# A fused graph and mixture-of-experts program: normalisations by groups of tiles, gate scores by rows, count transposes spread over the windows, x loads at stage ends

## The chip, the cores and the metric

The program runs on one core of a Trainium2 chip as one launch. The metric is device time in microseconds (us), the median of three runs. One further execution is taken under the hardware profiler; its rows are what the prediction reads.

## The reference, cut to what matters

Four layers follow each other, each on a normalised copy of the running rows `x` (1024 rows of 512, float32), and each added back to `x`:

```python
x = x + graph(layernorm(x), edges, weight, bias)
x = x + experts16(layernorm(x), gate_w, gate_b, w1, b1, w2, b2, gamma, beta)
x = x + sage_experts4(layernorm(x), gate_W, gate_b, Wl, bl, Wr, edges)
x = x + sampled_sets(layernorm(x), controller, f1, f2)
```

`graph` sets a 1024x1024 adjacency from the edge list, scales it by the inverse roots of the degrees and multiplies it with `x @ weight`. `experts16` scores every row against 16 experts (`scores = xf @ gate_w + gate_b`), keeps the top two, and adds their two-layer networks weighted by a softmax of the two scores. `sage_experts4` is two graph-averaging layers for each of four experts, again with the top two of four. `sampled_sets` forms groups of 16 rows, lets every (expert, set) pair pick the row with the largest controller logit of a group, and sends the result of a small network back to the picked row.

## The kernel before

The 1024 rows are eight tiles of 128 rows (t = 0 to 7). `x` stays in SBUF as `st.x`, and is also kept in DRAM as `x_dram`, into which the expert stages add their rows. The program is a row of blocks; each block is written out engine by engine, by hand, with semaphores between the engines, and all engines meet at a barrier before the next block starts. PE is the matrix engine, DVE the vector engine, ACT the scalar engine, POOL the GpSimd engine, SP the sync engine, which here only issues DMAs.

**The graph block** (`stage_graph`, lines 179 to 617). DVE normalises `x` (`norm_stats`, lines 97 to 103: eight aggregates, a copy of the variances into `var`, then `rsqrt_steps`, thirteen short steps; `norm_tile`, line 108, one instruction for a tile). PE turns each normalised tile (`turn_tile`, L169, four transposes), ACT copies it out (`take_tile`, L175). Then edge counts are built in 16 windows of 64 destination nodes: DVE writes one-hot rows (L407), PE multiplies ten of them per window into `ps_c` (L524), DVE adds the result to `exact` (`take_window`, L397), ACT makes the other one-hot factor beforehand (`low_hots`, L564 and L567). Two other jobs are laced into PE's windows. `weigh(m, c)` (L480) is one of the four steps of the projection of tile m; one follows each window. `turn_count(t)` (L492) transposes the counts of one tile in two halves, eight transposes; ACT takes the halves as signs (L585) and copies (L588) in `take_sign`, and the next `turn_count` waits for that, since there is one buffer. Behind window 12 come two turns (tiles 0, 1), behind 13 two (2, 3), behind 14 two (4, 5), behind 15 one (6); the last follows the projection of tile 4, and the projections of tiles 5 to 7 come after it. DVE joins counts and signs to `adj` tile by tile (L417, L419), takes the inverse root of the degrees (`dinv`), ACT and DVE split the projected rows in two parts (L604, L427), and PE multiplies with `adj` (L551, 16 per tile), while DVE adds each result to `x` (L435) and takes its row statistics (L79).

**The routing block** (first block of `stage_moe`, lines 727 to 909). DVE finishes the norm of all eight tiles, PE turns them, scores 512 rows at a time with the gate weights as the stationary operand (L881, into 16 partitions), ACT copies the scores (L906) and PE turns them back (L886). DVE then ranks the experts (L787 to L793), writes the gates (L813), and builds lists of rows by expert up to `rowlist` (L863). SP loads the first expert's weights, stores `xn` and `x`, stores the gates (L744), loads the second expert's `w1` and its small vectors, and waits for all of these. POOL gathers the rows of the first list (L767) when the stores are there.

**The expert block** (second block of `stage_moe`): 16 experts in a loop over gathered tiles; PE turns a gathered tile (L1043), multiplies with `w1` (L1058) and `w2` (L117), and POOL adds the rows into `x_dram`.

**The sampling inputs** (`sage_inputs`, lines 1313 to 1494). SP loads all tiles of `x` back (`load_x`, L85), DVE takes statistics (`x_stats`), finishes all norms, writes eight tiles (L108), and eight low parts (L1338); PE sums the rows of neighbours (`sum_rows`, L1210, 16 matmuls per tile, eight for each half of the sources).

**The sampling layers** (`sage_layers`) follow; at their end SP loads `x` again and DVE takes the statistics in the same block.

**The set block** (`stage_sets`, lines 1936 to 2232). DVE finishes the norms, PE turns eight tiles, scores all rows in two halves (L2124), DVE forms masks (L2046 to L2071), PE gathers by mask (L2149).

## Time and profile before

| | |
|---|---|
| median of three runs | 1178.85 us (1178.68 to 1186.28) |
| the profiled execution | 1192.72 us |
| its span, first to last instruction | 1190.9 us |
| PE busy | 1002.6 us (84%) |
| DVE busy | 619.9 us (52%) |
| ACT busy | 512.2 us (43%) |
| POOL busy | 198.8 us (17%) |
| mean granted PE clock | 0.918 of 2.4 GHz |

A share of busy time is a mean over the whole program. Since every block ends at a barrier, a block's length is set by its own last chain, and a saving inside one block moves all later blocks earlier by the same amount if that chain is shortened. The profiled execution lasted 13.9 us longer than the median.

### The profile page before, as it was taken

Reading aid. Unit: us, or ns where it says so; the run is one execution under the profiler, and the core shown is the slowest. Engines: PE = TensorE matmul, PEld = TensorE weight load, DVE = VectorE, ACT = ScalarE, POOL = GpSimd, SP = SyncE. Lnnn points to the kernel's source line nnn. Section 1 sums busy time; section 2 is a strip of 40 time slices with the busy share of each in tenths; the row PEclk is TensorE's granted clock in tenths of the full one; section 3 lists DMA queues with packets and bytes.
Section 4 is the critical chain, followed back from the end, with each engine's and each line's share of the span. In section 5 each row is a group of like instructions: output and inputs, shape, how many; then the busy total and the mean of one; then the engine's idle time right before and its main releaser. Section 6 shows DMA issues by size and latency. Waiting matters only on the chain. (4 is left out here: it accounts for less than half of the span.)

```text
span 1190.9 us, 18365 instructions
## 1 busy us (share of the span) xinstructions
PE 1002.6 (84%) x5424; PEld 778.7 (65%) x5425; DVE 619.9 (52%) x1471; ACT 512.2 (43%) x993; POOL 198.8 (17%) x257
## 2 busy tenths in 40 slices
PE   2787974889999898997097979979997999774898
PEld 1334551878898787886075758858885888662664
DVE  7784845665667575675454633333233324226535
ACT  6964601664656564564131233233233323222643
POOL 3000000222233222222000022112301320230100
PEclk9897986899999998999598989999998999896999
DMA  3002029696779999592211244434433542245221
GB/s 119 1 2 106 36 94 328 221 304 201 229 243 288 325 252 329 165 273 40 81 71 53 80 137 129 111 110 125 102 102 115 134 97 80 53 106 217 72 89 53
DMA packets 73797, 168.92 MB, mean 142 GB/s; under 512 B 7872, under 2 KB 8272, under 8 KB 73232
## 3 DMA queue, kind: packets, MB, share of 16 engines
q1 hardware_dynamic: 61040, 134.19, 33.6%
q0 software_dynamic: 12704, 34.06, 12.9%
q8 instruction: 29, 0.48, 0.2%
q14 instruction: 24, 0.20, 0.0%
HBM read 137.99 MB, written 30.24 MB: 141 GB/s over the span
## 5 line engine op out<-in xcount | busy, mean ns | idle before, releaser
L1058 PEld LDWEIGHTS ps_h<-rowsT,w_sb 128*128 128x128 f32 x1536 | 178.0, 195 | 3.5 <-issue 1.4
L1058 PE MATMUL ps_h<-rowsT,w_sb 128*128 128x128 f32 x1536 | 178.3, 278 | 1.0 <-ACT rowsT L1078 1.0
L117 PE MATMUL ps_y<-w_hl,hT_hl 128*128 128x512 f32 x576 | 148.7, 414 | 15.2 <-DVE hT_hl L1165 14.7
L117 PEld LDWEIGHTS ps_y<-w_hl,hT_hl 128*128 128x128 f32 x576 | 109.9, 196 | 47.0 <-DVE hT_hl L1165 22.5
L117 PE MATMUL ps_f<-w_hl,meanT 128*128 128x512 f32 x384 | 97.6, 406 | 2.5 <-DVEq L1766 2.5
L117 PE MATMUL ps_f<-w_hl,xnT 128*128 128x512 f32 x384 | 92.5, 390 | 0.0
L117 PEld LDWEIGHTS ps_f<-w_hl,meanT 128*128 128x128 f32 x384 | 75.1, 197 | 18.7 <-issue 2.9
L1128 DVE TENSOR_TENSOR w_hl<-w_sb,w_hl 128x1024 fp32r<-128x1024 f32 x64 | 75.4, 1220 | 14.6 <-ACT w_hl L1084 14.6
L117 PEld LDWEIGHTS ps_f<-w_hl,xnT 128*128 128x128 f32 x384 | 72.6, 189 | 15.2
L1675 ACT ACTIVATE h<-h 128x512 f32<-128x512 f32 x32 | 20.2, 632 | 133.8 <-DVE h L1778 133.8
L1102 ACT ACTIVATE hT<-ps_h,b1T 128x128 f32<-128x128 f32 x192 | 54.4, 365 | 52.7 <-PE ps_h L1058 52.4
L1084 ACT ACTIVATE w_hl<-w_sb 128x1024 fp32r<-128x1024 f32 x64 | 63.8, 1046 | 21.1 <-DMA w_sb<-in_L_ffn_w 21.0
L1842 PE MATMUL ps_g<-countT,aT 128*128 128x512 f32 x272 | 69.4, 400 | 0.0
L117 PE MATMUL ps_z<-w_hl,hT 128*128 128x512 f32 x204 | 63.3, 452 | 5.6 <-DVE hT L1801 5.6
L407 DVE TENSOR_SCALAR hot_code<-iota,ends 128x512 f16<-128x512 f16 x160 | 46.3, 349 | 25.0 <-PE ps_c L524 23.3
L1842 PEld LDWEIGHTS ps_g<-countT,aT 128*128 128x128 f32 x272 | 50.2, 189 | 11.1
L524 PE MATMUL ps_c<-hot_code,hot_lo 128*128 128x512 f16 x160 | 46.1, 433 | 8.9 <-DVE hot_code L407 5.8
L1613 POOL DMA_INDIRECT h_rows<-h_dram,index_h x21 | 27.1, 1289 | 154.8 <-POOLq L1657 141.9
L117 PEld LDWEIGHTS ps_z<-w_hl,hT 128*128 128x128 f32 x204 | 42.4, 218 | 16.0 <-DVE hT L1801 7.2
L117 PE MATMUL ps_z<-w_hl,mT 128*128 128x512 f32 x204 | 51.8, 402 | 0.0
L994 POOL COPY index<-rowlist 128x1 uint32 x24 | 11.9, 496 | 215.7 <-ACT shares L1076 215.7
L1257 DVE TENSOR_TENSOR w_hl<-x,w_hl 128x2048 fp32r<-128x2048 f32 x16 | 36.6, 2290 | 18.3 <-ACT w_hl L1251 11.1
(388 smaller groups left out, 1617.3 us busy)
## 6 DMA issues: line engine op xcount, KB each, us to landing
w_sb<-in_L_ffn_w SPq DMA_DIRECT2D x16, 2048.0 KB, 8.7
w_sb<-in_L_ffn_w SPq DMA_DIRECT2D x32, 1024.0 KB, 11.2
h_dram<-h SPq DMA_DIRECT2D x32, 257.0 KB, 3.1
x<-in_L_gnn_Wl SPq DMA_DIRECT2D x8, 1024.0 KB, 6.0
x<-in_L_gnn_Wr SPq DMA_DIRECT2D x8, 1024.0 KB, 5.5
f_sb<-in_L_ffn_f SPq DMA_DIRECT2D x2, 4096.0 KB, 14.6
count_dram<-count_rows SPq DMA_DIRECT2D x8, 512.0 KB, 2.6
affine<-in_L_ffn_b SPq DMA_DIRECT2D x16, 256.0 KB, 8.2
```

The source lines that it names most:

```text
L117: ins = pe.matmul(ps, left(a, i), right(b, i), start=start and u == 0, stop=stop and u == len(terms) - 1, **kw)
L407: dve.tensor_scalar(hot_code[:, i % G, :], iota_16[:, :], ends[:, 1, bass.ds(first + i, 1)], float(-WN * w), ALU.subtract, ALU.is_equal).t ...
L524: pe.matmul(ps_c[:, w % 2, :], low_hot(first, i), hot_code[:, i % G, :], start=i == 0, stop=True, skip_group_check=True).then_inc(slots_fr ...
L994: pool.tensor_copy(index[:, :], rowlist[:, bass.ds(following, 1)]).then_inc(index_ready, 1)
L1058: ins = pe.matmul(ps_h[:, f, :], w1_sb[:, b, c, f * P:(f + 1) * P], rowsT[:, c, :], start=c == 0, stop=c == DC - 1)
L1084: act.activation(w2_hl[:, b, 0, quarter(i), :], w2_sb[:, quarter(i), :], ACT.Copy).then_inc(w2_high, 1)
L1102: ins = act.activation(hT[:, f, :], ps_h[:, f, :], ACT.Gelu, bias=b1T[:, bass.ds(e * FC + f, 1)])
L1128: dve.tensor_tensor(w2_hl[:, b, 1, quarter(i), :], w2_sb[:, quarter(i), :], w2_hl[:, b, 0, quarter(i), :].bitcast(F32), ALU.subtract).then ...
L1257: dve.tensor_tensor(hl[:, 1, part, :], st.x[:, 0:DC, :], hl[:, 0, part, :].bitcast(F32), ALU.subtract).then_inc(ly.w_ready, 1)
L1613: pool.indirect_dma_start(out=out, out_offset=None, in_=dram, in_offset=bass.IndirectOffsetOnAxis(ap=index[:, :], axis=0)).then_inc(arrive ...
L1675: act.activation(h32[:, u % 2, 0:D], h32[:, u % 2, 0:D], ACT.Relu).then_inc(f_ready, 1)
L1842: ins = pe.matmul(ps_g[:, :], aT[:, 0, s, :], rows_of(part, s), start=s == 0 and part == 0, stop=s == TT - 1 and part == 1, skip_group_che ...
```

## The change

Six things are edited.

1. `norm_stats`, `x_stats` and `load_x` work on a range of tiles. The copy into `var` is gone; the variances are read in place.
2. In the graph block DVE norms tiles 0 to 5 while PE still mixes the last ones, into `h`, whose old content has been split by then. The routing block norms only tiles 6 and 7.
3. In the routing block the scores are made row tile by row tile with the turned rows as the stationary operand (into 128 partitions, no turn back, no ACT copy), laced between the turns; DVE ranks them in groups of 4, 2 and 2 tiles. The turn of `b1` moves behind, its copy `b1T` behind the gates.
4. SP's loads of the first expert's `w2` move behind the store of the gates, and SP's waits for the weights at the end of the block go.
5. Loads of `x` move from the head of the sampling inputs to the end of the expert block, and both there and at the end of the sampling layers SP issues the even tiles and ACT the odd ones. The sampling inputs and the set block take statistics, norms, turns and first uses by halves of four tiles; the statistics for the set block move into it.
6. In the count windows `weigh(0, c)` moves ahead of the windows, one `turn_count` follows each window from 11 on, and the last three are laced into the twelve `weigh` steps of tiles 5 to 7.

The core of the diff:

```diff
+                    if t == 3:
+                        norm_stats(dve, step, st, 0, 4)
+                    if t == 4:
+                        for u in range(4):
+                            norm_tile(dve, st, h, u)
+                    if t == 5:
+                        norm_stats(dve, step, st, 4, XN_THERE)
+                    if t == 6:
+                        for u in range(4, XN_THERE):
+                            norm_tile(dve, st, h, u)
...
                 pe.wait_ge(w_in, 32)
+                pe.wait_ge(lohi_ready, 1)
+                for c in range(DC):
+                    weigh(0, c)
...
-                    weigh(w // DC, w % DC)
                     if w >= 12:
-                        for t in ((0, 1), (2, 3), (4, 5), (6,))[w - 12]:
-                            pe.wait_ge(window_taken, 2 * t + 2)
-                            turn_count(t)
+                        pe.wait_ge(h_ready, 1)
+                    weigh(1 + w // DC, w % DC)
+                    if w >= 11:
+                        pe.wait_ge(window_taken, 2 * (w - 11) + 2)
+                        turn_count(w - 11)
...
+XN_THERE = 6
+SCORE_TILES = ((0, 4), (4, 6), (6, 8))
...
-                    for b in range(2):
-                        sp.wait_ge(w1_in[b], 16)
-                        sp.wait_ge(affine_in[b], 48)
-                        sp.wait_ge(w2_in[b], 16)
...
+                    for t in range(TT):
+                        if t == 2:
+                            pe.wait_ge(loaded, 48)
+                        if t >= 2:
+                            score_tile(t - 2)
+                        turn_tile(pe, ps_t, st, t, xn_ready, xnT_ready, xnT_turned, XN_THERE)
+                    score_tile(TT - 2)
...
+                    _, n, last = expert(act, EX // 2 - 1, 1)
+                    act.wait_ge(y_moved, (last + n + 2) * 16)
+                    load_x(act, st, 1)
...
-                norm_stats(dve, step, st)
-                for t in range(TT):
-                    norm_tile(dve, st, st.xn, t).then_inc(xn_ready, 1)
+                for first in (0, TT // 2):
+                    x_stats(dve, step, st, 2, first, first + TT // 2)
+                    norm_stats(dve, step, st, first, first + TT // 2)
+                    for t in range(first, first + TT // 2):
+                        norm_tile(dve, st, st.xn, t).then_inc(xn_ready, 1)
...
+                add_tie(0)
+                choose(0)
                 for t in range(4):
                     low(t)
-                add_tie(0)
-                choose(0)
-                low(4)
-                low(5)
                 add_tie(1)
                 take_mask(0)
                 block(0)
                 block(1)
+                low(4)
+                low(5)
                 short_mask(0)
```

Three places in the order of instructions. The first is PE in the graph block, from the last window's last count matmul (`ps_c`) on; `ps_m<-wgt,xnT` is a `weigh` step, `ps_t<-ident,exact` a `turn_count` (eight transposes), `ps_m<-h_hl,adj` the mixing. Before:

```order
L524 MATMUL ps_c<-hot_code,hot_lo 128x512
L480 MATMUL ps_m<-wgt,xnT 128x512
L492 MATMUL ps_t<-ident,exact 128x128 x8
L480 MATMUL ps_m<-wgt,xnT 128x512 x4
L492 MATMUL ps_t<-ident,exact 128x128 x8
L480 MATMUL ps_m<-wgt,xnT 128x512 x12
L551 MATMUL ps_m<-h_hl,adj 128x512 x48
```

The same place in the changed kernel:

```order
L537 MATMUL ps_c<-hot_code,hot_lo 128x512
L490 MATMUL ps_m<-wgt,xnT 128x512
L502 MATMUL ps_t<-ident,exact 128x128 x8
L490 MATMUL ps_m<-wgt,xnT 128x512 x3
L502 MATMUL ps_t<-ident,exact 128x128 x8
L490 MATMUL ps_m<-wgt,xnT 128x512 x3
L502 MATMUL ps_t<-ident,exact 128x128 x8
L490 MATMUL ps_m<-wgt,xnT 128x512 x3
L502 MATMUL ps_t<-ident,exact 128x128 x8
L490 MATMUL ps_m<-wgt,xnT 128x512 x3
L564 MATMUL ps_m<-h_hl,adj 128x512 x48
```

Sixteen `weigh` steps behind the last window have become twelve, and three turns stand among them, each with three steps between it and the next.

The second is PE in the routing block, up to the first of the two ranking products (`ps_r`); `ps_t<-ident` is the turn of a tile, `ps_q` and `ps_s` are scores, `ps_l<-ident,b_rows` is the turn of `b1`. Before:

```order
L874 MATMUL ps_l<-ident,b_rows 128x128
L169 MATMUL ps_t<-ident,xn 128x128 x16
L881 MATMUL ps_q<-xnT,gw 16x512 x4
L169 MATMUL ps_t<-ident,xn 128x128 x16
L881 MATMUL ps_q<-xnT,gw 16x512 x4
L886 MATMUL ps_s<-ident,scoreT 128x16 x8
L891 MATMUL ps_r<-both,before 128x128
```

The end of the same place in the changed kernel; ahead of these rows stand the turns of tiles 0 to 5 and the scores of tiles 0 to 3 in the same alternation, beginning with two turns:

```order
L886 MATMUL ps_s<-gw,xnT 128x16 x4
L169 MATMUL ps_t<-ident,h 128x128 x4
L886 MATMUL ps_s<-gw,xnT 128x16 x4
L169 MATMUL ps_t<-ident,h 128x128 x4
L886 MATMUL ps_s<-gw,xnT 128x16 x4
L898 MATMUL ps_l<-ident,b_rows 128x128
L886 MATMUL ps_s<-gw,xnT 128x16 x4
L903 MATMUL ps_r<-both,before 128x128
```

The scores no longer come in two lumps of 512 rows behind their turns, and the turn back of the scores is gone.

The third is SP's queue in the routing block; `w_sb` of 4x1024 is `w1`, of 4x512 a half of `w2`, `affine` the expert's small vectors. Before:

```order
L659 DMA affine<-in_L_ffn_beta 128x512
L664 DMA w_sb<-in_L_ffn_w 128x4x512 x2
L739 DMA xn_dram<-xn 128x8x512
L740 DMA x_dram<-x 128x8x512
L742 DMA x_dram<-x 128x512
L744 DMA xn_dram<-gates 128x8x16
L654 DMA w_sb<-in_L_ffn_w 128x4x1024
```

And now:

```order
L673 DMA affine<-in_L_ffn_beta 128x512
L748 DMA xn_dram<-h 128x8x512
L749 DMA x_dram<-x 128x8x512
L751 DMA x_dram<-x 128x512
L753 DMA xn_dram<-gates 128x8x16
L678 DMA w_sb<-in_L_ffn_w 128x4x512 x2
L668 DMA w_sb<-in_L_ffn_w 128x4x1024
```

The two halves of `w2` have moved past three stores and the wait for the gates.

## Rows read from the trace of the kernel before

**Rows 1.** Windows: length; busy us of PE, PEld, DVE, ACT, POOL; clock; DMA, GB/s.

```profile
83.40:133.00 49.60, 40.30 (x144) 20.15 (x144) 27.29 (x78) 21.02 (x55) 0.00 (x0) 0.86 0.21 85
...
167.60:210.30 42.70, 18.77 (x77) 8.70 (x77) 22.53 (x111) 5.82 (x11) 2.02 (x6) 0.66 0.88 300
```

**Rows 2.** Timeline of the graph block: start, us, engine, line, [idle before <-releaser].

```profile
79.51 2.62 PE L524 MATMUL ps_c<-hot_code,hot_lo 128*128 128x512 f16 x10 [0.40 <-DVE hot_code L407]
...
83.38 2.55 PE L524 MATMUL ps_c<-hot_code,hot_lo 128*128 128x512 f16 x10 [0.39 <-DVE hot_code L407]
...
86.63 1.04 PE L492 MATMUL ps_t<-ident,exact 128*128 128x128 f32 x8
...
89.65 1.06 PE L492 MATMUL ps_t<-ident,exact 128*128 128x128 f32 x8 [1.98 <-ACT count_rows L588]
...
111.14 4.45 PE L524 MATMUL ps_c<-hot_code,hot_lo 128*128 128x512 f16 x10 [0.72 <-issue]
...
121.80 10.47 PE L480 MATMUL ps_m<-wgt,xnT 128*128 128x512 f32 x24
...
126.65 1.22 DVE L417 SCALAR_TENSOR_TENSOR adj<-exact,sign 128x1024 fp32r<-128x1024 f32 x1
...
133.00 5.01 ACT L604 ACTIVATE h_hl<-h,dinv 128x512 fp32r<-128x512 f32 x8
```

**Rows 3.** Timeline, PE's first product ahead of the windows.

```profile
32.93 1.56 PE L512 MATMUL ps_c<-hot_code,hot_lo 128*128 128x512 f16 x5 [2.42 <-DVE hot_code L388]
```

**Rows 4.** Timeline, end of the graph block and routing block.

```profile
162.13 0.75 DVE L435 SCALAR_TENSOR_TENSOR x<-ps_m,dinv,x 128x512 f32<-128x512 f32 x1 [2.15 <-PE ps_m L551]
...
167.70 0.64 DVE L100 BATCH_NORM_AGGREGATE mv<-stats 128x2 f32<-128x6 f32 x8 [0.47 <-PEq L257]
...
171.15 0.48 PE L874 MATMUL ps_l<-ident,b_rows 128*128 128x128 f32 x1 [5.44 <-DMA b_rows<-in_L_ffn_b]
...
171.76 3.83 PE L169 MATMUL ps_t<-ident,xn 128*128 128x128 f32 x16
...
190.11 0.29 DVE L787 TENSOR_TENSOR score<-ps_s,gb 128x128 f32<-128x128 f32 x1 [14.29 <-PE ps_s L886]
...
206.38 1.17 POOL L767 DMA_INDIRECT rows<-xn_dram,rowlist  x1 [37.78 <-DVE rowlist L863]
...
210.34 0.71 PEld L1043 LDWEIGHTS ps_x<-ident,rows 128*128 128x128 f32 x4 [6.04 <-DMA rows<-xn_dram,rowlist]
```

**Rows 5.** Timeline, two runs of the 64 `w1` products of one tile.

```profile
212.48 10.28 PE L1058 MATMUL ps_h<-rowsT,w_sb 128*128 128x128 f32 x64 [1.02 <-ACT rowsT L1078]
...
545.62 7.31 PE L1058 MATMUL ps_h<-rowsT,w_sb 128*128 128x128 f32 x64
```

**Rows 6.** DMA issues over the whole run: count, median us to landing.

```profile
rows<-xn_dram,index POOLq DMA_INDIRECT x25, 7.3
```

**Rows 7.** Timeline, end of the expert block and start of the sampling inputs.

```profile
572.50 0.18 POOL L1036 COPY index<-rowlist 128x1 uint32 x1 [3.38 <-DMA x_dram<-y_out,index_y]
...
577.17 3.65 SPq L85 DMA_DIRECT2D x<-x_dram  x8
...
580.52 1.28 DVE L79 BATCH_NORM_STATS2 stats<-x 128x6 f32<-128x512 f32 x2 [13.79 <-DMA x<-x_dram]
...
587.09 0.64 DVE L100 BATCH_NORM_AGGREGATE mv<-stats 128x2 f32<-128x6 f32 x8
...
590.47 3.74 DVE L108 TENSOR_SCALAR xn<-x,mv,rstd 128x512 f32<-128x512 f32 x8
...
594.12 4.90 DVE L1338 TENSOR_TENSOR xn_hl<-xn,xn_hl 128x512 fp32r<-128x512 f32 x8
...
594.86 6.70 PE L1210 MATMUL ps_a<-xn_hl,countT 128*128 128x512 f32 x16 [1.37 <-DVE xn_hl L1338]
```

**Rows 8.** Timeline, start of the set block.

```profile
1083.08 0.64 DVE L100 BATCH_NORM_AGGREGATE mv<-stats 128x2 f32<-128x6 f32 x8 [0.54 <-PEq L1574]
...
1094.48 7.08 PE L2124 MATMUL ps_w<-xnT,ctl 128*64 128x512 f32 x16
```

More of the change, by code:

```diff
@@ L79, in row_stats, with load_x, x_stats @@
     return dve.bn_stats(st.stats[:, t, :], st.x[:, t, :])
-def load_x(sp, st):
-    for t in range(TT):
-        sp.dma_start(st.x[:, t, :], st.x_dram[t * P:(t + 1) * P, :]).then_inc(st.x_in[t // 2], 16)
-def x_stats(dve, step, st, number):
-    for t in range(TT):
+def load_x(eng, st, part):
+    for t in range(part, TT, 2):
+        eng.dma_start(st.x[:, t, :], st.x_dram[t * P:(t + 1) * P, :]).then_inc(st.x_in[t // 2], 16)
+def x_stats(dve, step, st, number, first=0, end=TT):
+    for t in range(first, end):
         if t % 2 == 0:
@@ L94, in x_stats, with norm_stats @@
     step(ins)
-def norm_stats(dve, step, st):
-    for t in range(TT):
+def norm_stats(dve, step, st, first=0, end=TT):
+    these = slice(first, end)
+    for t in range(first, end):
         ins = dve.bn_aggr(st.mv[:, t, :], st.stats[:, t, :])
     step(ins)
-    step(dve.tensor_copy(st.var[:, :], st.mv[:, :, 1]))
-    rsqrt_steps(dve, step, st.rstd[:, :], st.var[:, :], LN_EPS, st.half[:, :], st.tmp[:, :])
+    rsqrt_steps(dve, step, st.rstd[:, these], st.mv[:, these, 1], LN_EPS, st.half[:, these], st.tmp[:, these])
 def norm_tile(dve, st, xn, t):
@@ L574, in _ @@
                     take_tile(act, ps_t, st, t, xnT_ready, xnT_turned)
-                for k in range(4, EC // LB):
-                    low_hots(k)
                 def take_h(m):
@@ L773, in _ @@
                     step = kit.dve_chain.on(dve)
-                    norm_stats(dve, step, st)
-                    for t in range(TT):
+                    norm_stats(dve, step, st, XN_THERE, TT)
+                    for t in range(XN_THERE, TT):
                         norm_tile(dve, st, st.xn, t).then_inc(xn_ready, 1)
@@ L903, in _ @@
                         take_tile(act, ps_t, st, t, xnT_ready, xnT_turned)
-                    for q in range(2):
-                        act.wait_ge(scored_T, q + 1)
-                        act.activation(scoreT[:, q * 512:(q + 1) * 512], ps_q[:, q, :], ACT.Copy
-                                       ).then_inc(scoreT_ready, 1)
                     act.wait_ge(gap_ready, 1)
@@ L981, in _ @@
                             load_affine(sp, e + 2, b)
+                    _, n, last = expert(sp, EX // 2 - 1, 1)
+                    sp.wait_ge(y_moved, (last + n + 2) * 16)
+                    load_x(sp, st, 0)
                 @block.gpsimd
@@ L1444, in _ @@
                 turn(xn[:, 1, :], XN(1))
+                for t in range(2):
+                    sum_rows(pe, ps_a[:, t, :], st, xn_hl, t, many, rest, rest_in, rest_used, t + 1,
+                             low_ready if t == 0 else None, range(0, TT // 2))
                 for t in range(TT):
@@ L1708, in _ @@
                         split_high(act, st, ly, w1, 4 * e + 4)
-                    over_tiles(act, e, tile)
+                    tiles, first = over_tiles(act, e, tile)
+                act.wait_ge(z_moved, (first + tiles + 1) * 16)
+                load_x(act, st, 1)
             @block.vector
@@ L2026, in _ @@
                 step = kit.dve_chain.on(dve)
-                norm_stats(dve, step, st)
-                for t in range(TT):
-                    norm_tile(dve, st, st.xn, t).then_inc(xn_ready, 1)
+                for first in (0, TT // 2):
+                    x_stats(dve, step, st, 2, first, first + TT // 2)
+                    norm_stats(dve, step, st, first, first + TT // 2)
+                    for t in range(first, first + TT // 2):
+                        norm_tile(dve, st, st.xn, t).then_inc(xn_ready, 1)
                 dve.wait_ge(consts, 1)
@@ L2205, in _ @@
             def _(act):
-                for t in range(TT):
-                    take_tile(act, ps_t, st, t, xnT_ready, xnT_turned)
-                for t in range(TT):
-                    act.activation(xn_hl[:, 0, t, :], st.xn[:, t, :], ACT.Copy).then_inc(high_ready, 1)
+                for first in (0, TT // 2):
+                    for t in range(first, first + TT // 2):
+                        take_tile(act, ps_t, st, t, xnT_ready, xnT_turned)
+                    for t in range(first, first + TT // 2):
+                        act.activation(xn_hl[:, 0, t, :], st.xn[:, t, :], ACT.Copy).then_inc(high_ready, 1)
                 for t in range(TT):
```

128 lines of the change are left out of this document (61 added, 67 removed).

## The prediction

> **What bounds the kernel now.** I read the windows view first. In the count windows from 12 on, PE is busy 40.30 of 49.60 us, DVE 27.29, ACT 21.02, at a granted clock of 0.86; from the start of the routing block to its end PE is busy 18.77 of 42.70 us and DVE 22.53, while the DMA share is 0.88 [rows 1]. So PE sets the pace in the first stretch, and in the second no engine does: it is a chain of small steps over a busy transfer. Then I read the timeline of each place that the diff touches, for the wait that ends last there.
>
> In the graph block a count window takes 83.38 − 79.51 = 3.87 us. From window 12 to window 15 it is 111.14 − 83.38 = 27.8 us for three windows and six turns. The second turn behind window 12 waits 1.98 us for ACT, which must copy the first out of the one buffer, and the ten matmuls of window 15 take 4.45 us where window 12 took 2.55 [rows 2]: PE, with waits in this stretch, has fallen to the lower of its two clock levels for part of it. What follows is PE alone: twelve `weigh` steps in 10.47 us to 132.27. ACT's split of the projected rows, which needs them and `dinv`, starts at 133.00 [rows 2].
>
> In the routing block DVE waits 14.29 us for the scores, to 190.11; POOL's first gather is issued at 206.38, and PE starts on its rows at 210.34 [rows 4]. In the sampling inputs DVE waits 13.79 us for loads that SP issues only at 577.17, behind the barrier, 4.67 us after POOL's last instruction at 572.50; then norms of all tiles stand ahead of PE's first sum at 594.86, which ends 6.70 us later [rows 7]. The set block starts its norms at 1083.08 and its first scores of rows at 1094.48 [rows 8].
>
> The sum is made against the profiled execution, 1192.72 us: its span of 1190.9 and 1.8 around it. It lies 13.9 above the median of the runs; I take the saving off the median unchanged, and a rival below says otherwise.
>
> **A. Turns spread over the windows.** One turn (1.04 us for its eight transposes [rows 2]) per window makes the period 3.87 + 1.04 and about 0.4 for the change of operands, 5.3. ACT has a period for its copies, so the wait of 1.98 goes. Window 15 then starts at 79.51 + 4 × 5.3 = 100.7 instead of 111.14, and with its products, its `weigh` and a turn ends near 105. Twelve `weigh` steps of 10.47/12 = 0.87 and three turns of 1.2 are 14.1: PE is through at 119. Now `dinv` is late instead. The last turn ends at 116.4; ACT's sign (0.6), DVE's join for tile 7 (1.22 [rows 2], with its start 1.5) and the inverse root, 2.5 (the norm of eight tiles, 587.09 to 590.47, less aggregates and copy [rows 7]) give 121.2, and ACT starts at 121.4: 11.6 earlier.
>
> Against that stand the four `weigh` steps that now come ahead of the windows: 8 records of 10.47/24 = 0.44 are 3.5 us. PE waits 2.42 us there today [rows 3], which covers them to 1.1. I take the middle, 2.3; if they run at the lower level (twice 3.5) with no cover it is 7. **A = 11.6 − 2.3 = 9.3**, bounds 5 to 11.6.
>
> **Norms beside the mixing.** DVE waits 2.15 us for each mixed tile [rows 4]. Statistics of four tiles cost 0.32 + 2.53, of two 0.16 + 2.5, and a norm 3.74/8 = 0.47 [rows 7]: 2.85 + 1.87 + 2.65 + 0.94 = 8.3 us over four gaps of 8.6. So I cost it at nothing, hidden by PE's mixing; where one piece is longer than its gap the last tile is up to 1 us late.
>
> **B. Routing.** Two turns run at once. PE then waits for the gate loads, as it does today for 5.44 us to 171.15 [rows 4]: the load sets this start and does not move. From there six turns and eight score tiles of eight records, and the turn of `b1`. At the lower clock a turn is 3.83/4 = 0.96 [rows 4] and a record on 128 columns 10.28/64 = 0.16 [rows 5]: 6 × 0.96 + 8 × 1.28 + 0.5 = 16.5, end 187.6. At the upper one a turn is 1.04/2 = 0.52 [rows 2] and a record 7.31/64 = 0.114 [rows 5]: 10.7, end 181.9. I take the middle, 184.7, since the stretch shows 0.66 today [rows 1]: 5.4 before 190.11. Ranking the last group of two tiles instead of eight makes DVE's tail shorter, but the copy of `b1T` now stands in it; I let these cancel.
>
> The list is then ready at about 201. SP's queue still carries the same bytes at a DMA share of 0.88 [rows 1], and `w2` now goes behind the gates, so it ends where it did, near 206. The first gather used to be issued when that was drained, and its rows were there within 210.34 − 206.38 = 3.96 us [rows 4]; over the whole run a gather takes 7.3 [rows 6]. So this one costs between nothing and 3.3 more; I take 1.5. With the wait for weights gone, SP is free earlier, but POOL ended that block. **B = 5.4 − 1.5 = 3.9**, bounds 0.5 to 8.
>
> By the Trainium skill ("DMA: Bandwidth & Descriptors", section "Queues, rings and completion order") a DMA engine takes turns between the queues that have work, one whole packet from each. The gather would then not stand behind all of SP's backlog but pass between its packets: the loss would be near nothing and B 5.4; by the rows at 7.3 it is 3.3 and B 2.1. The landing time of the first gather tells which.
>
> **C. Sampling inputs.** The loads are now issued at about 572.6, in the time that the barrier takes anyway. Their first pair needed 580.52 − 577.17 = 3.35 us [rows 7], so it is there when the block starts at 577.2, and DVE starts 3.3 earlier. Half the tiles cost 4 × 0.64 = 2.56 in statistics (1.28 for two), 2.85 to finish them, 1.87 for norms, 4.90/2 = 2.45 for low parts: 9.75 [rows 7]. The second half ends at 577.2 + 19.5 = 596.7, where all ended at 599.02: 2.3. PE meanwhile does the first eight of sixteen records of tile 0, and of tile 1. Tile 0 ends at some 598, not 601.56 (3.5), and tile 1 has eight records fewer to come, at most 6.70/2 = 3.35 more. **C = 4.0**, bounds 2.3 to 6.5.
>
> **D. Set block.** The loads were early there already; what changes is that statistics move behind the barrier, which comes earlier by them, and that work goes by halves. By the same steps as in C the first four tiles are written at about 1084.9 and the last four at 1092.2; with their turns and one half of the scores (8 × 7.08/16 = 3.5) PE ends near 1097.2, where it ended at 1094.48 + 7.08 = 1101.56 [rows 8]: 4.4. At the lower clock it is 1099.8, or 1.8. The low parts of tiles 4 and 5, now behind the second block of masks, delay the next step by 0.4 to 1.3. **D = 3.0**, bounds 0.5 to 4.
>
> Nothing else moves: the expert loop and the sampling layers keep their instructions. The sum is 9.3 + 3.9 + 4.0 + 3.0 = 20.2 us: 1178.85 − 20.2 = 1158.65, say **1158.5**. With all lower bounds (8.3) it would be 1170.5, with all upper ones (30.1) 1148.7; for these to meet is unlikely, so the forecast's own range is 1150 to 1166.
>
> **Rivals.** *The window loop starts late.* The four early `weigh` steps run uncovered and slowly, so A is about 4 and the time 1164. For it: the loop's first products wait today, so PE has stood idle right before them. Against it: it waits 2.42 us, and the steps fill just that [rows 3]. 0.08.
>
> *The gather meets the backlog.* It lands after 7.3 us or later, B is 0.5 and the time 1162. For it: the share of 0.88 [rows 1] and the median [rows 6]. Against it: the backlog is short by 201. 0.08.
>
> *Halves and early loads don't help.* The barrier, or the loads beside POOL's last scatters, set the start of both blocks, and C and D come to nothing: 1178.85 − 13.2 = 1165.6. For it: the loads now share the DMA engines with the end of the expert block. Against it: 4.67 us lie idle there [rows 7]. 0.12.
>
> *The stalls belong to the profiled execution.* If its excess of 13.9 lies in the very waits that I take away, only 6.3 remain in the median: 1172.5. For it: window 15 ran slowly in it. Against it: an excess would lie over the whole span, of which these places are a tenth. 0.11.
>
> *The new rhythm costs the clock: slower.* If PE's gaps in the windows put it on the lower level throughout, ten matmuls take 4.45 instead of 2.55 [rows 2], a `weigh` step 0.87 more and a turn half as much again: 3.3 us a window. From six such windows the whole gain is gone, from ten the kernel is over 1% slower; all sixteen cost 53, and 1178.85 + 53 − 20.2 is some 1211. Against it: windows 11 and 12 ran at the upper level with the same waits of 0.4 [rows 2]. 0.03.
>
> That leaves 0.58 for the forecast. A measurement tells about 1%, 11.8 us, from no change. The forecast and the first three rivals are faster by more, but for a share of their lower ends: 0.85; the fourth and those ends are 0.12; 0.03 slower. The range of 1148 to 1171 leaves out the fourth rival's centre and the last.
>
> **What would show it.** Right: a period near 5.3 us in windows 12 to 15; ACT's split at 121 to 125; scores complete near 185 and the first gather issued near 201, with its rows there in 4 to 7 us; DVE's statistics starting right behind the barrier of the sampling inputs; the scored second half of the set block 3 us closer to the block before. Wrong: windows at 4.45 for ten matmuls before window 11; PE idle ahead of the mixing for a wait other than `dinv`; DVE still waiting for loads of `x`; a gather above 8 us.

## The result and the profile after

The changed kernel takes **1169.18 us** (median of four runs, 1166.40 to 1170.93) against 1180.67 of the kernel before in runs beside it: ratio 0.9893, 95% interval 0.9851 to 0.9935, so 1.07% or 12.6 us less by the ratio (11.5 by the medians). The forecast was 1158.5: the time lies inside the range of 1148 to 1171, but outside the forecast's own, 1150 to 1166. The gain is six tenths of the predicted 20.2.

The table cuts three profiled executions at the same events. "Before again" is a second profile of the kernel before (first experiment); the first one was a long execution. Each row is one execution, and rows whose instructions are the same differ by up to 4.2 us.

| stretch, us | before | before again | after |
|---|---|---|---|
| graph block, to ACT's split of the projected rows | 133.00 | 130.93 | 117.10 |
| mixing, to the start of the routing block | 34.66 | 35.08 | 35.54 |
| routing, to the issue of the first gather | 38.72 | 38.11 | 37.20 |
| from that issue to the start of the expert block | 3.98 | 3.81 | 6.38 |
| experts, to POOL's last instruction | 362.14 | 359.46 | 358.92 |
| barrier | 4.70 | 4.69 | 4.70 |
| sampling inputs, to ACT's split of the first half of Wl | 34.95 | 34.63 | 31.08 |
| sampling layers, to POOL's last instruction | 460.81 | 456.61 | 460.70 |
| barrier and set block, to the end of the scores | 28.53 | 28.73 | 28.25 |
| the rest | 89.41 | 89.35 | 89.43 |
| span | 1190.90 | 1181.40 | 1169.30 |

The graph block gave 14 to 16 us, the sampling inputs 3.6 to 3.9, the set block next to nothing, and the routing block became longer: 43.58 us in its two rows, against 42.70 and 41.92.

First the graph block. This is its timeline after the change, what answers to [rows 2]:

```profile
79.64 2.58 PE L537 MATMUL ps_c<-hot_code,hot_lo 128*128 128x512 f16 x10 [0.50 <-DVE hot_code L407]
82.05 1.02 PE L490 MATMUL ps_m<-wgt,xnT 128*128 128x512 f32 x2
82.91 1.04 PE L502 MATMUL ps_t<-ident,exact 128*128 128x128 f32 x8
...
97.59 2.56 PE L537 MATMUL ps_c<-hot_code,hot_lo 128*128 128x512 f16 x10 [0.49 <-issue]
...
112.08 2.74 PE L490 MATMUL ps_m<-wgt,xnT 128*128 128x512 f32 x6
...
117.10 5.02 ACT L616 ACTIVATE h_hl<-h,dinv 128x512 fp32r<-128x512 f32 x8 [1.65 <-DVEq L423]
```

Window 11 starts at 79.64, where it started at 79.51. Four periods later window 15 starts at 97.59, at the upper clock level (2.56 us for ten matmuls), and PE is through with the projections near 114.8; ACT waits for `dinv`. No turn waits for ACT any more.

Next the windows view, as in [rows 1]: the graph block from window 12 on, then the scores, then the routing block in three stretches (length; busy us of PE, PEld, DVE, ACT, POOL; clock; DMA share, GB/s).

```profile
83.00:117.00 34.00, 30.62 (x137) 16.45 (x135) 26.90 (x79) 20.51 (x53) 0.00 (x0) 1.00 0.31 125
156.30:174.80 18.50, 18.43 (x89) 18.32 (x89) 2.99 (x27) 3.58 (x6) 0.00 (x0) 0.50 1.02 382
...
152.64:172.64 20.00, 17.98 (x88) 17.61 (x89) 6.13 (x42) 4.78 (x8) 0.87 (x5) 0.51 0.90 322
172.64:180.64 8.00, 3.33 (x15) 2.93 (x14) 5.20 (x30) 0.21 (x1) 0.00 (x0) 0.50 0.45 142
180.64:192.64 12.00, 0.79 (x16) 0.58 (x16) 8.64 (x29) 0.00 (x0) 1.17 (x1) 0.50 1.02 378
```

And the timeline of the routing block, what answers to [rows 4]:

```profile
166.30 1.73 PE L886 MATMUL ps_s<-gw,xnT 128*128 128x16 f32 x8
...
174.79 0.19 DVE L792 TENSOR_TENSOR score<-ps_s,gb 128x32 f32<-128x32 f32 x1 [3.36 <-PE ps_s L886]
...
178.63 1.14 SPq L678 DMA_DIRECT2D w_sb<-in_L_ffn_w  x2
...
189.84 1.17 POOL L774 DMA_INDIRECT rows<-xn_dram,rowlist  x1 [36.24 <-DVE rowlist L871]
...
196.22 1.09 PE L1055 MATMUL ps_x<-ident,rows 128*128 128x128 f32 x4 [8.36 <-PEq L738]
```

The graph block's clock is 1.00 where it was 0.86. In the routing block PE is busy for 18.43 of 18.50 us of scoring, and its clock is 0.50 throughout: the lower level, 1.2 GHz. The eight score records of a tile take 1.73 us. The scores are complete 174.79 − 152.64 = 22.1 us behind the block's start; before it was 190.11 − 167.66 = 22.4. From 172.64 to 180.64 the DMA share falls to 0.45, since the stores are done and `w2` stands behind the gates; then it is full again, just when the gather comes, which needs 6.4 us.

The sampling inputs, answering to [rows 7]:

```profile
555.02 1.76 SPq L85 DMA_DIRECT2D x<-x_dram  x4
555.02 1.81 ACTq L85 DMA_DIRECT2D x<-x_dram  x4
555.14 0.18 POOL L1048 COPY index<-rowlist 128x1 uint32 x1 [3.38 <-DMA x_dram<-y_out,index_y]
...
559.87 2.47 DVE L79 BATCH_NORM_STATS2 stats<-x 128x6 f32<-128x512 f32 x4 [10.50 <-PEq L971]
...
576.68 2.49 DVE L1353 TENSOR_TENSOR xn_hl<-xn,xn_hl 128x512 fp32r<-128x512 f32 x4
```

The loads are issued 4.8 us ahead of the barrier's release, and DVE starts right behind it. The last low part ends 19.3 us behind the first statistics; the working had 19.5.

The set block, answering to [rows 8]:

```profile
1057.27 2.47 DVE L79 BATCH_NORM_STATS2 stats<-x 128x6 f32<-128x512 f32 x4 [12.85 <-PEq L1593]
...
1067.83 5.29 PE L2146 MATMUL ps_w<-xnT,ctl 128*64 128x512 f32 x8 [0.69 <-ACT xnT L175]
...
1069.85 1.92 DVE L108 TENSOR_SCALAR xn<-x,mv,rstd 128x512 f32<-128x512 f32 x4
...
1073.05 1.10 PE L169 MATMUL ps_w<-ident,xn 128*128 128x128 f32 x8
...
1076.30 3.65 PE L2146 MATMUL ps_w<-xnT,ctl 128*64 128x512 f32 x8 [0.69 <-ACT xnT L175]
```

The first half of the scores takes 5.29 us, the second, of equal size, 3.65: the first ran at the lower level. Tile 4 is normalised near 1070.3, but its turn waits in PE's order behind those scores, to 1073.05.

### The profile page after: what moved, and what is told of

It is laid out like the page before. It is cut to its first block and busy times, and to the rows that moved or that the text cites. A ratio compares the mean times of both kernels' runs of the same rounds, so it can differ in the third digit from the quotient of the medians.

```text
span 1169.3 us, 18516 instructions
## 1 busy us (share of the span) xinstructions
PE 997.7 (85%) x5464; PEld 788.9 (67%) x5465; DVE 624.9 (53%) x1521; ACT 511.2 (44%) x991; POOL 199.6 (17%) x257
## 3 DMA queue, kind: packets, MB, share of 16 engines
q1 hardware_dynamic: 59888, 132.09, 32.9%
## 5 line engine op out<-in xcount | busy, mean ns | idle before, releaser
L117 PE MATMUL ps_y<-w_hl,hT_hl 128*128 128x512 f32 x576 | 145.4, 406 | 15.2 <-DVE hT_hl L1180 14.8
L117 PEld LDWEIGHTS ps_y<-w_hl,hT_hl 128*128 128x128 f32 x576 | 107.4, 191 | 46.3 <-DVE hT_hl L1180 22.6
L1694 ACT ACTIVATE h<-h 128x512 f32<-128x512 f32 x32 | 20.2, 632 | 133.9 <-DVE h L1799 133.9
L117 PEld LDWEIGHTS ps_z<-w_hl,hT 128*128 128x128 f32 x204 | 42.7, 219 | 16.2 <-DVE hT L1822 7.3
L537 PE MATMUL ps_c<-hot_code,hot_lo 128*128 128x512 f16 x160 | 40.7, 387 | 7.8 <-DVE hot_code L407 6.0
```

The costliest lines, as they stand in the source:

```text
L117: ins = pe.matmul(ps, left(a, i), right(b, i), start=start and u == 0, stop=stop and u == len(terms) - 1, **kw)
L537: pe.matmul(ps_c[:, w % 2, :], low_hot(first, i), hot_code[:, i % G, :], start=i == 0, stop=True, skip_group_check=True).then_inc(slots_fr ...
```

## The experiments

**Which part gave the time.** Three runs: the kernel before once more; the kernel before with the turns alone; the changed kernel without them.

```diff
# e1: in the kernel before, PE's windows and ACT's copies of the graph block as changed
+                for c in range(DC):
+                    weigh(0, c)
...
+                    weigh(1 + w // DC, w % DC)
+                    if w >= 11:
+                        pe.wait_ge(window_taken, 2 * (w - 11) + 2)
+                        turn_count(w - 11)
...
# e2: in the changed kernel, the same places back to
+                    weigh(w // DC, w % DC)
                     if w >= 12:
...
+                        for t in ((0, 1), (2, 3), (4, 5), (6,))[w - 12]:
+                            pe.wait_ge(window_taken, 2 * t + 2)
+                            turn_count(t)
...
```

> The kernel before, unchanged, for a second profile. Theory 1 (the traces of before and after: the turns of the counts gave most, the sampling inputs 3.9 us, routing and set block nothing): its graph block ends within 1 us of 167.7 us, where the first profile had it, and windows 14 and 15 again take 4.45 us for ten matmuls. Theory 2 (part of the 21.6 us between the two profiles belongs to the first profile alone): windows 14 and 15 at 2.5 us, the graph block over by 158 to 163 us, and the span 8 to 12 us shorter than 1190.9.

> The kernel before with the count turns spread over the windows and nothing else. Theory 1: graph block over at about 152 us, everything behind it as long as before; 8 to 12 us faster than before, so nearly the whole gain of the changed kernel. Theory 2 (the gain comes in four parts of 3 to 9 us, as predicted): 5 to 9 us faster, and the rest of the gain is missing.

> The changed kernel with the order of weigh steps, turns and ACT's copies in the graph block as before. Theory 1: graph block over at 160 to 168 us, the gain against before shrinks to 2 to 5 us, which is the sampling inputs. Theory 2: 8 to 12 us faster than before remain.

The kernel before again took 1183.13 us (span 1181.4). The timeline of its windows 14 and 15:

```profile
100.14 3.73 PE L524 MATMUL ps_c<-hot_code,hot_lo 128*128 128x512 f16 x10 [1.04 <-issue]
109.86 3.99 PE L524 MATMUL ps_c<-hot_code,hot_lo 128*128 128x512 f16 x10 [1.20 <-issue]
```

Both windows are slow here too, if by less, so the fall of the clock in this stretch belongs to the kernel; each theory had part of it right. The same trace has three turns that wait 1.99 us for ACT, 6.0 together, and its two slow windows lose 2.7 us against the 2.5 of a fast one; no run separates these two parts. The turns alone give a ratio of 0.9864 (0.9830 to 0.9898), 16 us, no less than the whole change. Without them the changed kernel stands at 0.9989 (0.9965 to 1.0012) of the kernel before. So the turns are the gain, and all else together is worth 1.3 us, between 4.1 faster and 1.4 slower, where I had predicted 10.9. That interval still holds the 3.6 to 3.9 which the sampling inputs gave in the traces, but its middle lies 2.5 below, and the table's two routing rows grew by 0.9 to 1.7: the routing block was the first place to look.

**The scores.** They are made as before, while the norms stay ahead.

```diff
# e3
+                    for q in range(2):
...
                         for c in range(DC):
...
+                            ins = pe.matmul(ps_q[:, q, :], gw[:, c, :], st.xnT[:, c, q * 512:(q + 1) * 512],
...
-                        if t >= 2:
-                            score_tile(t - 2)
...
+                        ins = pe.transpose(ps_s[:, t, :], scoreT[:, t * P:(t + 1) * P], st.ident[0:EX, 0:EX])
# e10, in the changed kernel, behind the scores of each tile
+                        pe.matmul(ps_r[:, :], st.xnT[:, 0, t * P:(t + 1) * P], st.x[:, 0, :], start=True, stop=True)
```

> The changed kernel with the scores made as before (gate weights stationary, 512 rows at a time, ACT copy, turn back, all tiles ranked at once), the norms still ahead. Theory 1 (the row-by-row scores all run at the lower clock, 1.73 us for a tile, and so lose what the lacing gains): scores complete 18 to 23 us behind the start of the block, as against 22.1 in the changed kernel, and the total is the same within 2 us. Theory 2 (the laced scores did save and the saving was lost behind): scores complete 27 us or more behind the start, and the total is 3 to 5 us longer than the changed kernel's.

> The changed kernel with one more product behind the scores of each tile (512 columns of x, into a bank that is overwritten later; its result is not used). It tells why the row-by-row scores are slow. Theory 1 (products of 16 columns leave PE at the lower clock although it is busy, and wide ones bring it back): from the second or third tile on a tile's eight score records take 0.9 to 1.0 us instead of 1.73, and a turn 0.5 instead of 1.09. Rival (a score record of 0.22 us is the price of a 128-column weight load whatever the clock): the records stay at 1.7 us a tile throughout, or fall only with the clock shown at 1.0 by less than a third.

With the old scores the kernel takes 1162.46 us, ratio 0.9813 (0.9786 to 0.9840): better than the changed kernel's 0.9893. Its timeline in the routing block, which starts at 153.08:

```profile
157.19 5.62 PE L889 MATMUL ps_q<-xnT,gw 128*16 128x512 f32 x8 [0.78 <-ACT xnT L175]
...
165.98 3.61 PE L889 MATMUL ps_q<-xnT,gw 128*16 128x512 f32 x8 [0.69 <-ACT xnT L175]
...
170.80 0.29 DVE L794 TENSOR_TENSOR score<-ps_s,gb 128x128 f32<-128x128 f32 x1 [13.13 <-PE ps_s L894]
...
187.27 1.17 POOL L777 DMA_INDIRECT rows<-xn_dram,rowlist  x1 [33.23 <-DVE rowlist L872]
...
193.45 0.18 POOL L1022 COPY index<-rowlist 128x1 uint32<-128x1 uint32 x1 [5.01 <-POOLq L741]
```

PE is back at the upper level in the second lump (3.61 after 5.62), and the scores are complete 17.7 us behind the start, not 22.1. So the row-by-row form cost 4.4 us there, of which DVE's ranking by groups gives back 1.4 (from the last scores to the gap of the best two it takes 0.8 us instead of 2.2): the gather is issued 34.2 us behind the start instead of 37.2. My expectation that both forms are equal was wrong, in favour of the old one.

Timeline of the run with a wide product behind each tile's scores:

```profile
165.01 1.73 PE L886 MATMUL ps_s<-gw,xnT 128*128 128x16 f32 x8
...
169.28 1.29 PE L886 MATMUL ps_s<-gw,xnT 128*128 128x16 f32 x8
...
171.36 0.60 PE L169 MATMUL ps_t<-ident,h 128*128 128x128 f32 x4
171.80 0.96 PE L886 MATMUL ps_s<-gw,xnT 128*128 128x16 f32 x8
```

From the fifth tile on, with the fourth in between at 1.29, a tile's score records fall from 1.73 to 0.96 us and a turn from 1.06 to 0.60, later than theory 1 had it. The price of a score record was the clock's, not the weight load's; with the same records and no wide product the clock stayed down for 18.5 us of a busy engine. The extra products cost more than they return in this block (gather issued 41.5 us behind the start; the one run took 1170.16 us): this measures a cause and is no remedy.

**The gather and the queue ahead of it.**

```diff
# e4: w2 ahead of the stores, in the changed kernel (e8: with the old scores as well)
                     load_affine(sp, 0, 0)
+                    load_w2(sp, 0, 0)
+                    load_w2(sp, 0, 1)
                     rows_of = xn_dram.rearrange("(t p) d -> p t d", p=P)
...
-                    load_w2(sp, 0, 0)
-                    load_w2(sp, 0, 1)
# e7: with the old scores, the second expert's first loads move into the expert block
-                    load_w1(sp, 1, 1)
-                    load_affine(sp, 1, 1)
...
+                    load_w1(sp, 1, 1)
+                    load_affine(sp, 1, 1)
                     for half in range(2):
# e9: as e8, and
-                        for t in range(q * TT // 2, (q + 1) * TT // 2):
+                        for t in (range(XN_THERE), range(XN_THERE, TT))[q]:
                             turn_tile(pe, ps_t, st, t, xn_ready, xnT_ready, xnT_turned, XN_THERE)
...
-                    step(row_stats(dve, st, t))
+                    ins = row_stats(dve, st, t)
+                    if t < TT - 1:
+                        step(ins)
```

> The changed kernel with the two halves of the first w2 issued ahead of the stores again. Theory 1 (behind the gates they are still moving when the first gather is issued, and it waits for them): the first gather's rows are there 3.8 to 4.2 us after its issue, as before, where the changed kernel took 6.4; the time from the block's start to the gather's issue stays at 37.2 us within 0.5. Rival (the gather is slow for another reason, such as the second expert's w1 behind it or the stores that now come earlier): it still takes 6 us or more.

> The changed kernel with the scores made as before and with the second expert's w1 and small vectors loaded at the head of the expert block, behind the first gather. Theory 1 (the gather waits for what SP has issued ahead of it): rows there 4 to 5 us after issue, expert block starts 1.5 to 2.4 us earlier than in the run with the old scores alone, total 1160 us within 2. Rival (w2 alone holds it up): still 6 us, total 1162.5.

> The changed kernel with the scores made as before and the halves of the first w2 ahead of the stores again: the two parts that the runs so far show to lose. Theory 1: gather issued 34.2 us behind the start of the routing block, its rows there after 4.0, and unlike with the second w1 moved behind the gather no later wait of the first two experts for weights; 1160 us within 2, or 2.3 below the run with the old scores alone. Rival (earlier weights hold up the stores, and the start of the expert block moves by less): 1162 to 1163 us.

> As the run with old scores and w2 ahead, with the turns of tiles 4 and 5 ahead of the first lump of scores, where PE waits for the gate weights and ACT's copies, and the last row statistics of the graph block without a wait for their end. Theory 1: the barrier behind the mixing comes 0.5 to 0.7 us after DVE's last instruction instead of 1.1 to 1.2, and the scores complete up to 1 us earlier: 1 to 1.5 us less. Rival: below what these runs can tell, and one of the two parts gives nothing in its stretch.

With `w2` ahead the gather's rows are there 3.95 us after issue (one run, 1164.10 us):

```profile
189.02 1.17 POOL L774 DMA_INDIRECT rows<-xn_dram,rowlist  x1 [35.94 <-DVE rowlist L871]
192.97 0.18 POOL L1021 COPY index<-rowlist 128x1 uint32<-128x1 uint32 x1 [2.79 <-POOLq L738]
```

That is what theory 1 expected, and it looked like a price of `w2`. The next runs corrected it. With the second expert's `w1` moved behind the gather, its rows are also there after 3.9, but the first experts pay. Timeline of that run, which starts its routing block at 153.76:

```profile
187.97 1.17 POOL L775 DMA_INDIRECT rows<-xn_dram,rowlist  x1 [33.25 <-DVE rowlist L870]
191.86 1.09 PE L1056 MATMUL ps_x<-ident,rows 128*128 128x128 f32 x4 [5.86 <-PEq L741]
...
208.29 2.00 ACT L1097 ACTIVATE w_hl<-w_sb 128x1024 fp32r<-128x1024 f32 x2 [4.40 <-DMA w_sb<-in_L_ffn_w]
...
217.54 7.31 PE L1071 MATMUL ps_h<-rowsT,w_sb 128*128 128x128 f32 x64
```

The second tile's `w1` products start at 217.54, 25.7 us behind PE's first turn of gathered rows; with the old scores alone it was 211.51 − 193.46 = 18.1. The total is 1167.89 (0.9869, 0.9844 to 0.9893), not the expected 1160. And with the old scores and `w2` ahead the gather is issued early, at 34.2, but needs 6.6 us (timeline):

```profile
187.78 1.17 POOL L777 DMA_INDIRECT rows<-xn_dram,rowlist  x1 [33.24 <-DVE rowlist L872]
194.43 0.18 POOL L1022 COPY index<-rowlist 128x1 uint32<-128x1 uint32 x1 [5.49 <-POOLq L741]
```

The last run is the clearest. With the turns of tiles 4 and 5 ahead of the first lump, which here ran at the upper level, the scores are complete 14.0 us behind the block's start at 152.89. Its timeline and one row of its windows:

```profile
166.85 0.29 DVE L796 TENSOR_TENSOR score<-ps_s,gb 128x128 f32<-128x128 f32 x1 [9.37 <-PE ps_s L896]
...
168.81 5.21 SPq L758 DMA_DIRECT2D x_dram<-x  x1
174.06 0.58 SPq L760 DMA_DIRECT2D xn_dram<-gates  x1
...
185.37 1.17 POOL L779 DMA_INDIRECT rows<-xn_dram,rowlist  x1 [31.52 <-DMA xn_dram<-gates]
...
193.34 0.18 POOL L1024 COPY index<-rowlist 128x1 uint32<-128x1 uint32 x1 [6.81 <-POOLq L743]
```

```profile
152.89:184.89 32.00, 14.55 (x77) 7.05 (x77) 19.26 (x98) 5.59 (x11) 0.87 (x5) 0.75 0.97 321
```

The gather is released by the store of the gates, which SP can issue only at 174.06, behind the store of `x`, and its rows take 8.0 us. Counted from the routing block's start, the expert block begins at 40.9 (`w2` ahead), 40.4 (old scores), 40.9 (both), 40.5 (early turns); 41.9 and 42.7 before; 43.6 in the changed kernel; 38.1 only where bytes were moved out. Scores that are complete anywhere from 14 to 22 us end in the same place, and the DMA share is 0.97 over the first 32 us. So in these runs the transfer of weights and stores ends the block. In the kernel before the gather met a queue that had run dry (3.8 to 4.0 us from issue to use), so there the chain of small steps still ended it, 1 to 2 us later. The changed kernel misses the bound by 3 us, because its slow scores and the gates hold back `w2` while the queue runs half empty.

How the backlog holds up the gather is in the DMA view (queue: packets, MB, share of 16 engines; `q1` carries SP's transfers, `q0` the gather). The first row is the changed kernel, the second the run with the second expert's `w1` moved, each over the 3.5 us that follow the gather's issue (189.84 to 193.34 and 187.97 to 191.47):

```profile
q1 hardware_dynamic: 539, 1.39, 102.8%
```

```profile
q0 software_dynamic: 80, 0.27, 29.2%
```

Beside the full queue the gather has moved nothing in that time; beside the empty one it is through. In steps of half a microsecond its first packets come 1.5 to 2.0 us behind the issue where SP's queue is empty, 3.5 to 4.0 in the changed kernel, 3.0 to 3.5 with the old scores, 2.0 to 2.5 with the old scores and `w2` ahead and 4.5 to 5.0 with early turns: each time as the share of SP's queue falls. From then on packets of both move side by side.

In the run with early turns the barrier came 0.4 us after DVE's last instruction instead of 1.1 to 1.2, as expected of the wait that it drops. The totals are 1166.99 for old scores with `w2` ahead (0.9833, 0.9807 to 0.9860), where 1160 was expected, and 1164.25 with early turns (0.9814, 0.9790 to 0.9839). Old scores alone had 1162.46: `w2` ahead adds nothing to them, since their gates come early enough to leave the queue nearly full (behind the block's first 4 us its share was 0.82 or more in the 4-us pieces up to the gather's issue), and the differences between the three are below what these runs tell. The run with early turns and the one with old scores alone both beat the changed kernel and stand level. The early turns brought the scores 3.7 us forward where up to 1 was expected, and the total did not follow.

**Sampling inputs and set block.**

```diff
# e6 and e11: the x loads of both engines leave the end of the expert block
-                    load_x(sp, st, 0)
...
-                    load_x(act, st, 1)
...
# e6: at the head of the sampling inputs, even tiles first
+                load_x(sp, st, 0)
+                load_x(sp, st, 1)
# e11: there in the order of the tiles
+                for t in range(TT):
+                    sp.dma_start(st.x[:, t, :], st.x_dram[t * P:(t + 1) * P, :]).then_inc(st.x_in[t // 2], 16)
# e5: set block as before
-                for first in (0, TT // 2):
-                    x_stats(dve, step, st, 2, first, first + TT // 2)
-                    norm_stats(dve, step, st, first, first + TT // 2)
...
+                norm_stats(dve, step, st)
...
```

> The changed kernel with the loads of x back at the head of the sampling inputs, all issued by SP (even tiles first), halves kept. From the start of that block to ACT's split of the first Wl half it took 34.95 us before and 31.1 in the changed kernel. Theory 1 (the early issue is worth 3.3 us, the halves the rest): 34 to 35.5 us. Rival (the halves are worth the 3.9, and the wait for the loads is hidden anyway): 31 to 32 us.

> The changed kernel with the loads of x at the head of the sampling inputs, issued by SP in the order of the tiles as before, halves kept. The run with the loads at the head issued the even tiles first, so the first pair came late (6.25 us behind the start). From the start of the block to ACT's split of the first Wl half it took 34.95 us before and 31.1 in the changed kernel. Theory 1 (early loads give 3 us or more, halves the rest of about 1): 33.5 to 34.5 us. Rival (the halves give most): 31.5 to 33 us.

> The changed kernel with the set block as before: statistics of all tiles ahead of the barrier, norms, turns and scores by whole sets; the loads of x from two engines stay. Theory 1 (the halves gave nothing, since PE makes the first half of the scores at the lower clock in 5.3 us and the turns of tiles 4 to 7 wait behind it): from POOL's last instruction of the sampling layers to the end of the scores 27 to 28.5 us, as against 28.3 in the changed kernel, and the same total within 2 us. Rival (the halves gave 3 us as predicted, and something else in the block took it): 30 us or more, total 3 us longer.

The first of these put the odd tiles last, so that DVE waited 6.25 us for its first pair: 36.05 us, no clean undoing (one run, 1175.88 us). In the order of the tiles the wait is 3.3 us, as before, and the stretch is 35.72 us (one run, 1173.70 us); in the changed kernel it is 31.08, before 34.95 and 34.63. The early issue is worth 4.6 us, and halves behind late loads cost 0.8 to 1.1. A likely reason, which no run isolates, is the second chain of short steps for the inverse root that they add, 2.5 us on DVE. That is outside both expectations, beyond theory 1.

Without the halves the set block takes 28.6 us in the stretch of the table, with them 28.25, and the total is 1169.70 (0.9896, 0.9858 to 0.9934), the changed kernel's. The halves give 0.4 us at most between these two profiles, as theory 1 had it. All fourteen profiles say a little more: without halves (four) the stretch takes 28.3 to 28.7 us, with them 28.2 to 28.7 in seven and 26.3 to 26.6 in three, the three in which the first half of the scores ran at the upper level. Halves pay 2 us when PE is at that level, and nothing otherwise.

## Why the prediction was right or wrong

The direction was right. One term was larger than predicted, one came as predicted, and two failed. That the time lies inside the stated range owes something to luck: A gave 4.5 to 6.6 us more than its term, which covered most of the 4.8 to 5.6 that B and the 2.5 to 2.7 that D fell short.

- *A, the turns.* The mechanism was right and the term too small: 9.3 predicted, bounds 5 to 11.6; 13.8 to 15.9 in the traces, 16 by the run with the turns alone. Three sizes failed. The start of the windows was charged 2.3 us for the early `weigh` steps, and window 11 is late by 0.13: the wait in [rows 3] covers them. The period was put at 5.3, and it is (97.59 − 79.64)/4 = 4.5: a turn adds 0.6 us to a window's 3.87, less than its own 1.04, and the 0.4 for a change of operands stands in no row. Together 5.4 us at window 15; the rest is `dinv`, 1.2 us sooner. The rivals of a late start and of a slow rhythm are both out: the clock is 1.00 from window 12 on, where it was 0.86.
- *Norms beside the mixing: nothing, up to 1.* The last mixed tile is added to `x` 32.9 us behind ACT's split, where it was 32.8 and 33.2. The barrier behind it comes 0.7 us later, which goes away with the wait for the last statistics.
- *B, routing: 3.9 predicted, bounds 0.5 to 8; −0.9 to −1.7 measured.* This is the step that failed, twice. First, "I take the middle" of the two clock levels: the scores ran at the lower one throughout, and a record took 0.216 us, more than the 0.16 of [rows 5], so the saving of 5.4 was 0.3. The 0.16 was no price of the lower level: the granted clock over those 10.28 us was 0.71, a mixture of the two. Second, and deeper, the step let the gather's issue set the block's end. [Rows 1] had the answer: 42.70 us at 300 GB/s and a share of 0.88 is a block that transfers almost without a pause. A chain made shorter inside it can win only what the transfer leaves, 1 to 2 us by the runs. The rival on the gather named the backlog, and its 7.3 us was near the 6.4 measured, but it put the loss beside a gain that was not there. By the Trainium skill ("DMA: Bandwidth & Descriptors", section "Queues, rings and completion order"), with engines that take turns between queues, the gather should have lost next to nothing; it needed 6.2 to 8.0 us in every run where it met a full queue, and 3.8 to 4.0 where the queue had run dry or nearly so. The measurement decides here: the gather's packets did not pass between SP's while that queue was full, but began as its share fell. Whether they were ready to be taken earlier, the trace does not show. That the queue would stand half empty for 8 us, because `w2` now waits for the gates, I did not see: "it ends where it did" was wrong.
- *C, sampling inputs: 4.0 predicted, 3.6 to 3.9 measured.* Right in size and time, but the share of the halves was wrong: with late loads they lose about 1.
- *D, set block: 3.0 predicted, 0.3 to 0.5 measured.* The barrier did come 4.8 us earlier (5.26 us behind POOL's last instruction, not 10.1), and the block gave 4.6 of it back. The condition was in the text, "at the lower clock it is 1.8"; what was missing is that PE's order puts the turns of tiles 4 to 7 behind the slow first half. In the run with the old scores the first half ran at the upper level, and the stretch took 26.25, a gain of 2.3 to 2.5.
- *The stalls of the profiled execution.* Of the 9.5 us between the two profiles of the kernel before, 2.1 lay in the graph block and 6.9 in the experts and the layers, which the change doesn't touch. So most of what was read as waste in the windows was the kernel's own, and this rival was a small part of the miss.

What stays open: the old scores took 6.7 us off the median (9.4 by the ratios, since the runs of the kernel before beside them were longer), and the routing block explains 3.2 of them. In the profiles another 2.0 lie in the set block, by the clock of its first half, and 3.3 in the sampling layers; these blocks have the same instructions, and no run tells whether their gain comes with the kernel or with the execution.

## What to carry to other kernels

Before a chain is made shorter, read the DMA share and the bytes of its block: where the share is near one, as here, work out when the transfer would end if the queue never ran empty, for a shorter chain cannot win more than that. Here a load put behind a late event made a gap, and bytes moved out of the block came back as waits in the next one. When a product is split into narrow pieces to lace it, work it out at both clock levels and take the dearer one: here PE was busy for 18.43 of 18.50 us and stayed at the lower one. Take the price of a level from a stretch whose granted clock is that level alone. Test each part of a large change alone: here one part was all the gain, one part earned, and one lost about what that earned.

## What was not expected of the hardware

The sampling layers, whose instructions are the same, took from 456.3 to 461.0 us in fourteen profiles, and this goes largely with the clock. The first row covers their first 456 us in the kernel before; the others cover 30 us that start 55 us in: the kernel before, before again, the changed kernel, and the changed kernel with the old scores.

```profile
612.15:1068.15 456.00, 411.59 (x1880) 333.30 (x1878) 165.09 (x303) 140.49 (x196) 81.59 (x120) 0.93 0.37 101
667.15:697.15 30.00, 27.72 (x125) 22.14 (x124) 16.47 (x46) 9.70 (x12) 2.39 (x4) 0.89 0.27 91
```

```profile
661.71:691.71 30.00, 27.67 (x128) 22.13 (x127) 16.83 (x46) 10.85 (x13) 3.54 (x6) 0.94 0.28 100
```

```profile
645.92:675.92 30.00, 27.73 (x125) 22.11 (x124) 16.52 (x46) 9.61 (x12) 2.40 (x4) 0.89 0.27 89
```

```profile
640.98:670.98 30.00, 27.66 (x135) 22.34 (x135) 18.30 (x48) 10.85 (x13) 3.54 (x6) 1.00 0.35 119
```

In the same 30 us PE has issued 125, 128, 125 and 135 matmuls at 0.89, 0.94, 0.89 and 1.00; their layers took 460.8, 456.6, 460.7 and 457.4 us. Of all fourteen, the five at 0.94 or 1.00 there took 456.3 to 458.5 us and eight of the nine at 0.89 took 459.9 or more; one of these took 457.7. After the same waits the clock comes back at another moment from one execution to the next, so that a part worth 2 or 3 us can be seen in the trace of its own stretch and hardly in the time of the whole.

Two more numbers. A busy engine stayed at the lower level for 18.5 us, and, with a wide product behind each tile's scores, rose while the fourth tile was scored. And the barrier at the end of the expert block is released 4.7 us after POOL's last instruction, in every run (4.69 to 4.70); loads issued in that time, from SP and ACT, left it as it was.
